# Attention: each sum of values in two parts of 256 columns, the second part one group of exponentials later

**Trace summary.** One profiled execution on the slowest core, in us unless ns is written; L12 is line 12 of the kernel. 1 busy time (PEld: TensorE's weight loads), 2 busy tenths in 40 slices (PEclk: granted clock), 3 DMA queues, 4 the chain that ended last, 5 costly groups with the idle time before them and its releaser, 6 DMA issues. The chain is left out here.

```text
span 1280.3 us, 16229 instructions
## 1 busy us (share of the span) xinstructions
PE 1075.5 (84%) x5850; PEld 383.4 (30%) x5850; DVE 809.3 (63%) x1180; ACT 946.0 (74%) x888; POOL 341.3 (27%) x230
## 2 busy tenths in 40 slices
PE   4656877778779996656998999989998998899996
PEld 3222333333234443222222222222222222234443
DVE  5688999898756664753465466547564443266554
ACT  4676756575368885216988998888988999987884
POOL 3015768676511211321142003300231000001110
PEclk9777999898879998776999999989998999999999
DMA  3001001110011110001110111111110111101112
GB/s 105 10 1 49 34 33 49 35 48 33 1 34 34 34 34 0 1 1 34 24 28 9 24 23 22 26 26 26 25 26 9 42 26 26 44 7 34 34 34 66
DMA packets 24208, 36.73 MB, mean 29 GB/s; under 512 B 7362, under 2 KB 11970, under 8 KB 24130
## 3 DMA queue, kind: packets, MB, share of 16 engines
q1 hardware_dynamic: 24130, 35.71, 10.3%
HBM read 16.82 MB, written 6.29 MB: 18 GB/s over the span
## 5 line engine op out<-in xcount | busy, mean ns | idle before, releaser
L2089 ACT ACTIVATE att_prob<-score_s_ps 128x1536 f32<-128x1536 f32 (+1 forms) x410 | 477.6, 1241 | 56.9 <-PE score_s_ps L1890 54.3
L1905 PE MATMUL score_o_ps<-att_prob,att_va 128*32 128x512 f32 x2048 | 279.3, 618 | 0.0
L1890 PE MATMUL score_s_ps<-att_q_st,att_k_st 32*128 32x512 f16 x1024 | 156.7, 393 | 41.8 <-ACT att_prob L2089 30.9
L741 POOL TENSOR_TENSOR scan_hc<-scan_state,scan_c_rep 128x1024 f32<-128x1024 f32 x64 | 152.4, 2397 | 69.9 <-DVE scan_state L698 69.7
L698 DVE TENSOR_TENSOR_SCAN scan_state<-scan_decay,scan_drive_ps 128x1024 f32<-128x1024 f32 x64 | 143.2, 2271 | 0.8 <-POOL scan_hc L741 0.8
L348 PE MATMUL scan_y_ps<-scan_hc,all_ident 128*128 128x512 f32 x256 | 131.1, 639 | 8.6 <-DVE scan_y_sb L717 6.5
L676 ACT ACTIVATE scan_c_rep<-scan_c_ps 128x1024 f32<-128x1024 f32 x64 | 65.4, 1022 | 84.4 <-PE scan_c_ps L348 84.3
L1890 PEld LDWEIGHTS score_s_ps<-att_q_st,att_k_st 32*128 32x128 f16 x1024 | 37.2, 91 | 254.1 <-ACT att_prob L2089 187.5
L1852 POOL TENSOR_TENSOR guest_qm<-guest_mem,guest_q_sb 128x512 f32<-128x512 f32 x48 | 61.2, 1278 | 189.7 <-DVE guest_mem L2201 170.9
L691 DVE TENSOR_TENSOR scan_drive_ps<-scan_drive_ps,ssm_du_t 128x1024 f32<-128x1024 f32 x64 | 77.5, 1220 | 14.7 <-PE scan_drive_ps L348 14.6
L348 PE MATMUL scan_drive_ps<-ssm_bc,ssm_sel 96*128 96x512 bf16 x128 | 40.8, 402 | 48.8 <-DVE scan_state L698 39.0
(11 more groups left out here) (313 smaller groups left out, 1710.1 us busy)
## 6 DMA issues: line engine op xcount, KB each, us to landing
ffn_w_sel<-w_split SPq DMA_DIRECT2D x16, 512.0 KB, 3.3
w_split<-scan_w_parts SPq DMA_DIRECT2D x8, 512.0 KB, 2.9
att_q_st<-hv_part SPq DMA_DIRECT2D x64, 64.0 KB, 2.1
att_k_st<-hv_part SPq DMA_DIRECT2D x64, 64.0 KB, 2.1
ln_x_half<-in_x SPq DMA_DIRECT2D x8, 256.0 KB, 2.7
scan_w_raw<-in_w1e SPq DMA_DIRECT2D x8, 256.0 KB, 3.3
scan_w_raw<-in_w2e SPq DMA_DIRECT2D x8, 256.0 KB, 3.5
out<-store_out SPq DMA_DIRECT2D x8, 256.0 KB, 2.6
```

Source lines behind the costliest of these rows:

```text
L741: pool.tensor_tensor(hc[:, n % 4, :], state[:, n % 2, :], c_rep[:, n % 4, :], ALU.mult).then_inc(weighed.sem, 1)
L1890: last = pe.matmul(s_ps[e % 2][:, k, :], k_st[rows, g % 2, kc * P:(kc + 1) * P], q_st[rows, g % 2, HALVES[half]], start=True, stop=True)
L1905: last = pe.matmul(o_ps[half][32 * j:32 * j + 32, :], va[:, g % 2, kc, j, :], prob[:, (GH * v + j) % RING, :], start=kc == 0, stop=kc == K ...
L2089: act.activation(prob[:, first % RING:first % RING + k, :], s_ps[e % 2][:, 0:k, :], ACT.Exp).then_inc(exped.sem, 1)
```

**Starting point.**

- median of 3 runs: 1280.29 us (1277.09 to 1282.15)
- the profiled execution: 1282.18 us, its span 1280.3 us
- mean granted TensorE clock: 0.931 of full
- TensorE matmul (PE) busy: 1075.5 us, 84%
- ScalarE (ACT) busy: 946.0 us, 74%
- VectorE (DVE) busy: 809.3 us, 63%
- exponentials (L2089), 410 instructions: 477.6 us busy
- sums of values (L1905), 2048 matmul records: 279.3 us busy, 618 ns each
- scores (L1890), 1024 matmul records: 156.7 us busy, 393 ns each
- the attention, first to last sum of values: 591.3 to 1130.5 us of the span

**Task.**

```python
Q = _l2norm(Q)                      # B, H, T, D = 4, 16, 1024, 8
K = _l2norm(K)
scores = jnp.einsum('bhqd,bhkd->bhqk', Q, K) * jax.nn.softplus(temp)
attn = jax.nn.softmax(scores, axis=-1)
out = jnp.einsum('bhqk,bhkd->bhqd', attn, V).transpose(0, 2, 1, 3).reshape(Bx, Tx, C)
return _lin(out, Wo, bo)
```

**Patch.**

`values` is called twice for every `v`. Part 0 multiplies columns 0 to 255 of the four probability tiles, part 1 columns 256 to 511, each with its own weight loads. Part 0 keeps the place that the whole sum had and does the waiting; part 1 comes in the next group, and it alone signals that the tiles are used. At the end of the attention what is left is done at once.

```diff
-                def values(v):
+                def values(v, part):
                     g, u = divmod(v, U)
                     half, kc = divmod(u, KC)
...
+                    cols = slice(part * HALF // 2, (part + 1) * HALF // 2)
+                    if part == 0:
+                        if u == 0:
+                            pe.wait_ge(valued.sem, valued.at(0, g))
+                        if kc == 0:
+                            pe.wait_ge(out_done.sem, out_done.before(0, g * 2 + half, 2))
+                        if u == 0 and g > G and g % G == 1:
+                            pe.wait_ge(added.sem, added.at(g // G - 1, 1))
+                        pe.wait_ge(exped.sem, exped.at(group_of(GH * v + GH - 1)))
                     for j in range(GH):
-                        last = pe.matmul(o_ps[half][32 * j:32 * j + 32, :], va[:, g % 2, kc, j, :],
-                                         prob[:, (GH * v + j) % RING, :], start=kc == 0, stop=kc == KC - 1)
-                    last.then_inc(used.sem, 1)
+                        last = pe.matmul(o_ps[half][32 * j:32 * j + 32, cols], va[:, g % 2, kc, j, :],
+                                         prob[:, (GH * v + j) % RING, cols], start=kc == 0 and part == 0,
+                                         stop=kc == KC - 1 and part == 1)
+                    if part:
+                        last.then_inc(used.sem, 1)
...
                 for e in range(GROUPS + BEHIND):
                     if e < GROUPS:
                         scores(e)
-                    while done < V and group_of(GH * done + GH - 1) <= e - BEHIND:
-                        values(done)
+                    while done < 2 * V and (e == GROUPS + BEHIND - 1 or
+                                            group_of(GH * (done // 2) + GH - 1) + done % 2 <= e - BEHIND):
+                        values(*divmod(done, 2))
                         done += 1
```

More of the change, by code:

```diff
@@ L1892, in scores @@
                     last.then_inc(scored.sem, 1)
-                def values(v):
+                def values(v, part):
                     g, u = divmod(v, U)
                     half, kc = divmod(u, KC)
[L1897 to L1903, removed]
-                    for j in range(GH):
-                        last = pe.matmul(o_ps[half][32 * j:32 * j + 32, :], va[:, g % 2, kc, j, :],
-                                         prob[:, (GH * v + j) % RING, :], start=kc == 0, stop=kc == KC - 1)
-                    last.then_inc(used.sem, 1)
+                    cols = slice(part * HALF // 2, (part + 1) * HALF // 2)
[7 more added lines that the diff above has]
+                        pe.wait_ge(exped.sem, exped.at(group_of(GH * v + GH - 1)))
+                    for j in range(GH):
+                        last = pe.matmul(o_ps[half][32 * j:32 * j + 32, cols], va[:, g % 2, kc, j, :],
[3 more added lines that the diff above has]
+                        last.then_inc(used.sem, 1)
                 def project(i, h):
```

**Outcome.** The edit cost 0.64% of the run time.

The kernel with the change takes 1288.36 us (median of 20 runs), the kernel before 1278.81 us (20 runs); the ratio is 1.0064, 95% interval 1.0048 to 1.0079. It is slower by 0.6%, or 8.2 us (0.0064 x 1278.81); the two medians taken by themselves differ by 9.6 us.

What follows compares the result with a forecast made beforehand. TensorE and ScalarE together bound the first three batches, ScalarE nearly alone the last. The sum 1280.3 - 13 - 2 + 16 + 2 = 1283 us was put at 1285 for weight loads, range 1268 to 1302 us.

Steps and rivals of the forecast that it cites:

- TensorE and ScalarE bound the attention together in the first three batches, ScalarE in the last: Attention: from 700 to 820 us TensorE busy 113.40 of 120 us, ScalarE 107.67; in the last batch ScalarE 125.26 of 130.
- The switch costs 0.14 us per pass of values; 115 more passes in the guest batches cost 16 us: Guest batches, TensorE nearly full: each added pass pays one switch between score and value shape, 0.14 us; 115 cost 16 us.
- Evening out gives 13 us back in the guest batches: Three guest batches: even load could take away some 22 us of TensorE's idle time over 409 us; 13 counted as recovered.
- The last batch: 2 gained, 2 paid: Last batch: 2 of 4.7 us come back from evening out; it has room for most added switches and pays 2 us.
- The short matmuls may hide their weight loads less well: TensorE's passes of values: shorter matmuls may hide weight loads less well, so the forecast went from 1283 to 1285 us.

**Why the range held the time, and which steps of the forecast were off.**

The main cause of the slowdown: splitting a sum over two groups makes TensorE change more often between the shape of scores (32 rows by 128 columns of the array) and that of values (128 by 32), and in the three batches in which TensorE also does the next batch's work (the guest work) it has too little idle time that this could fill. ScalarE then waits longer for its scores.

The figures are for the time from the first output copy to the 23rd, which is the part with guest work. There the passes of values rose from 175 to 280, and each added pass costs TensorE 0.14 us: 105 x 0.14 = 14.7 us. The passes of scores rose from 215 to 280; two groups of scores side by side took 0.53 us and take 0.32 us each apart, 0.11 us more, but only 32 of these 65 pairs had really followed each other without a wait, which makes 3.5 us. The sum of 18.2 us is an estimate; the trace has TensorE busy 17.3 us more there (381.43 against 364.15) and idle 6.7 us less (13.36 against 20.03), so the part grew by 10.6 us, and ScalarE's waits for scores by 9.7 us (51.7 against 42.0). The granted clock does not explain it: over this part it was 0.97 before and 0.98 after. The Trainium skill says in "TensorEngine Tiling (Array Packing)", Tiling Modes, that changing the tiling mode drains TensorE. The trace agrees: columns and weight loads are the same in two lone halves and in two side by side, and the lone ones take 0.14 us more.

Three runs separate this from its rivals. With the two halves of each sum side by side, so with all the added instructions and no added pass, the kernel took 1279.44 us, a ratio of 1.0015 (0.9988 to 1.0042) to the kernel before. With the sums whole and one group later it took 1280.05 us, 1.0014 (0.9990 to 1.0038). With parts of 448 and 64 columns, placed as in the change, it took 1291.3 us, 1.0089 (1.0055 to 1.0123). The doubled instructions alone and the delay alone could each still carry a part of up to 5 us by these intervals; neither showed a loss that can be told from none.

Point by point:

- "TensorE and ScalarE bound the attention together in the first three batches, ScalarE in the last" held. The same split cost 10.6 us where guest work runs and gave 1.7 us back in the last batch; with the split in the last batch alone the ratio was 0.9980 (0.9954 to 1.0006).
- "The switch costs 0.14 us per pass of values; 115 more passes in the guest batches cost 16 us" held in size: 105 passes in the slightly shorter part counted here, 14.7 us, and 17.3 us of added busy time of TensorE in all.
- Left out: the way back. Score passes of two groups that used to stand side by side, in groups without values, now have values between them. At 0.11 us for the 32 that had followed each other without a wait this is some 3.5 us, and the timeline of the kernel before showed it, as 0.53 us for five tiles.
- "Evening out gives 13 us back in the guest batches" is the step that was off by most. TensorE's idle time there fell by 6.7 us. The forecast reckoned with some 22 us of idle time and took somewhat over half of it back. The part counted here had 20.0 us, but 9.5 us of them were three long waits for ScalarE, one in each batch (3.70, 3.11 and 2.71 us), and these stayed (3.13, 3.53 and 3.10 us). Nor was it the evenness that filled the rest: with parts of 448 and 64 columns, which even out only a little, the idle time fell by 6.2 us. Work that is added to an engine falls in part into its idle time, even or not.
- "The last batch: 2 gained, 2 paid" had both terms too small. TensorE was busy 6.5 us more and idle 8.2 us less there, so the batch gained 1.7 us. With 448 and 64 columns it took 135.8 us against 135.9, so the added passes cost nothing there.
- "The short matmuls may hide their weight loads less well", for which the forecast went from 1283 to 1285 us, did not happen: two halves side by side took 1.00 us, as one whole sum. The Trainium skill says in "TensorE: Matmul & The Clock Gate", Part 2, that TensorE pulls weight loads ahead of matmuls in flight when the row groups do not conflict or the load goes into the background weight buffer; the equal 1.00 us agrees with weight loads that are hidden.

So in the guest batches the forecast had 16 us paid and 13 regained, 3 us of loss, and the profiled executions show 17.3 us paid and 6.7 regained, 10.6 us. That the forecast of 1285 us, slower by 0.4%, came close to the measured 0.6% is in part luck: 2 us added for weight loads that cost nothing pointed the same way as the gain that did not come, the last batch gained 1.7 us, and in the profiled executions the time before the first copy, which the change does not touch, was 3.0 us shorter.

A part of the result lies elsewhere. Of the 10.6 us some 2.3 come at the start of the third batch's heads:

```profile
867.63 0.39 PE L1890 MATMUL score_s_ps<-att_q_st,att_k_st 32*128 32x512 f16 x2 [0.39 <-ACT att_prob L2094]
869.58 0.60 PE L1890 MATMUL score_s_ps<-att_q_st,att_k_st 32*128 32x512 f16 x1 [1.56 <-DMA att_k_st<-hv_part]
870.11 1.94 PE L1907 MATMUL score_o_ps<-att_prob,att_va 128*32 128x256 f32 x16
```

TensorE waits 1.56 us for the keys there, and the double pass behind takes 1.87 us (870.11 to 871.98) instead of 1.01. In the kernel before, the wait at this place was 0.21 us. The kernel with the halves side by side showed nearly the same there (a wait of 1.32 us and a pass of 1.75), so this part need not come from the placement. Whether the doubled instructions make those transfers land later, or something else does, was not tried; in that kernel's timed runs the loss is not clear of zero.

**What to carry to other kernels.**

- Before splitting a TensorE pass to even out its load, count how often the array changes its shape of tiles, both ways: here an added pass cost 0.14 us and, where it parted two passes of the other shape that had followed each other without a wait, 0.11 us more. Halves that stand side by side were free.
- Price the split where TensorE is nearly full and where it has slack apart: the same added passes cost 10.6 us in three batches and nothing in the fourth, so a split can be kept to the stage with slack.
- Look at what an engine's idle time is made of before counting it as recoverable: here half of TensorE's 20 us were three long waits that a more even load left as they were, and most of the other half filled up under the added work, with equal and with unequal parts alike.

**What the hardware showed that was not expected.**

Doubling the matmuls and weight loads of a column-tiled f32 product (4096 records of 256 columns for 2048 of 512) cost nothing on TensorE when they followed each other: 1.00 us a pass in both kernels, and 281.1 against 279.3 us busy in all.

A short wait was followed by a stretch at half the granted clock. In the kernel after, TensorE waits 0.39 us until 867.63 and 1.56 us until 869.58, and right behind them the clock is 0.50, the 1.2 GHz level, from 870 to 872 us:

```profile
870.00:872.00 2.00, 2.00 (x18) 0.62 (x17) 0.00 (x0) 1.45 (x1) 0.00 (x0) 0.50 0.13 25
```

Later, after the attention, the kernel with the change has such a stretch that the kernel before doesn't have. First the kernel before, then the kernel after:

```profile
1180.00:1190.00 10.00, 10.00 (x50) 4.84 (x49) 7.44 (x18) 8.82 (x11) 1.21 (x2) 1.00 0.00 1
```

```profile
1180.00:1190.00 10.00, 10.00 (x44) 4.75 (x43) 6.32 (x13) 6.13 (x7) 1.21 (x2) 0.83 0.01 0
```

The end of the kernel from the last output copy on took 149.2 us before and 151.1 us after. The kernel with 448 and 64 columns had both as well (0.83, 151.1 us); those with the halves side by side and with the split only in the last batch had neither (1.00, 149.1 us). The wait in front of it is the same in both kernels, yet the work behind it ran at full clock before and at half after:

```profile
1173.90 0.66 PE L1121 MATMUL att_b_ps<-all_ident,att_z_tok 128*128 128x128 f32 x4 [2.00 <-DVE att_z_tok L1160]
```

```profile
1179.80 0.90 PE L1121 MATMUL att_b_ps<-all_ident,att_z_tok 128*128 128x128 f32 x4 [2.01 <-DVE att_z_tok L1160]
```

Why the clock fell behind one and not behind the other is open; it may be up to 2 us of the measured 8.2.
